# Attention of the next tile in pieces between the FFN matmuls of the present tile

**Trace summary.** One profiled execution on the slowest core, in us unless ns is written; L12 is line 12 of the kernel. 1 busy time (PEld: TensorE's weight loads), 2 busy tenths in 40 slices (PEclk: granted clock), 3 DMA queues, 4 the chain that ended last, 5 costly groups with the idle time before them and its releaser, 6 DMA issues.

```text
span 1350.4 us, 16360 instructions; the slowest of 8 cores (1338.9 to 1350.4 us)
## 1 busy us (share of the span) xinstructions
PE 1163.0 (86%) x5868; PEld 556.7 (41%) x5868; DVE 533.1 (39%) x910; ACT 387.9 (29%) x657; POOL 76.8 (6%) x134
## 2 busy tenths in 40 slices
PE   1657767566577699999999999999999999999996
PEld 0334434333333244444444444444444444444442
DVE  4488888888886212111221222112121222112211
ACT  2246556575664230031032023013003102201300
POOL 2001101111111000000000000000000000000000
PEclk9988877878788799999999999999999999999998
DMA  9535656656552902202201110210220120000000
GB/s 245 172 109 173 217 172 209 212 171 234 168 185 96 223 0 63 94 1 50 75 32 32 66 60 3 91 63 0 63 78 17 34 92 32 1 32 32 1 32 32
DMA packets 66801, 123.66 MB, mean 92 GB/s; under 512 B 38017, under 2 KB 39041, under 8 KB 66706
## 3 DMA queue, kind: packets, MB, share of 16 engines
q1 hardware_dynamic: 50354, 67.65, 17.3%
q0 software_dynamic: 16368, 54.96, 11.2%
HBM read 72.69 MB, written 41.94 MB: 85 GB/s over the span
## 4 chain that ended last, share of the span: by engine, by line
PE 77%; DVE 10%; issue 7%; DMA 4%; ACT 1%; SPq 1%; DVEq 0%; ACTq 0%; POOL 0%; POOLq 0%
PE bank L697 33%; PE bank L716 33%; PE bank L622 7%; DMA wo_s<-woT 3%; DVE bn L489 2%; DVE tern L449 2%; DVE bn L399 1%; PE bank L680 1%; DVE tern L455 1%; DMA xn2T<-xn_d 1%; DVE xr L481 1%; PE bank L624 1%; PE bank L645 1%; PE bank L637 0%; DVE xn L416 0%
## 5 line engine op out<-in xcount | busy, mean ns | idle before, releaser
L697 PE MATMUL bank<-xn2T,w 128*128 128x512 bf16 x2048 | 445.7, 380 | 12.0 <-DMA xn2T<-xn_d 12.0
L716 PE MATMUL bank<-w,r 128*128 128x512 fp8e4 x2048 | 443.3, 379 | 0.0
L387 ACT ACTIVATE r<-bank 128x512 bf16<-128x512 f32 x256 | 152.8, 597 | 686.0 <-PE bank L697 686.0
L697 PEld LDWEIGHTS bank<-xn2T,w 128*128 128x128 bf16 x2048 | 200.9, 98 | 255.7 <-issue 15.7
L716 PEld LDWEIGHTS bank<-w,r 128*128 128x128 bf16 x2048 | 200.4, 98 | 242.0 <-issue 0.6
L572 DVE TENSOR_TENSOR r<-r 128x1024 bf16<-128x1024 bf16 x128 | 88.6, 692 | 352.7 <-ACT r L387 352.7
L587 DVE TENSOR_TENSOR ymul<-bank,srow 128x512 f32<-128x512 f32 x64 | 44.3, 692 | 348.7 <-PE bank L716 348.7
L622 PE MATMUL bank<-wod,xnT 128*128 128x512 bf16 x512 | 143.1, 430 | 17.4 <-DVE xr L481 17.4
L622 PEld LDWEIGHTS bank<-wod,xnT 128*128 128x128 bf16 x512 | 53.8, 109 | 89.4 <-issue 51.4
L309 ACT ACTIVATE junk<-wu 128x1024 bf16<-128x1024 f32 x64 | 67.1, 1048 | 69.3 <-DMA wu<-wfc 42.2
L610 PE MATMUL bank<-xnT,wbt_b 128*128 128x256 bf16 x128 | 29.9, 415 | 61.9 <-ACT xnT L303 61.9
(11 more groups left out here) (72 smaller groups left out, 610.0 us busy)
## 6 DMA issues: line engine op xcount, KB each, us to landing
wu<-wfc SPq DMA_DIRECT2D x32, 512.0 KB, 3.9
x_d<-xr POOLq DMA_DIRECT2D x32, 512.0 KB, 3.4
wu<-wproj SPq DMA_DIRECT2D x32, 512.0 KB, 4.0
xr<-x_d SPq DMA_DIRECT2D x32, 512.0 KB, 3.3
y_out<-xr POOLq DMA_DIRECT2D x32, 512.0 KB, 2.9
xr<-x_in POOLq DMA_DIRECT2D x24, 512.0 KB, 5.4
xn_d<-xn POOLq DMA_DIRECT2D x32, 256.0 KB, 6.2
xr<-x_in SPq DMA_DIRECT2D x8, 512.0 KB, 15.5
```

The lines of the kernel that those rows point to most:

```text
L387: sc.activation(out=r2[:, hc], in_=pW[hc % 2][:], func=AF.Relu).then_inc(a_relu, 1)
L697: last = te.matmul(pW[hc % 2][:], w1[:, hc, dc], xn2T[:, i % 2, dc], start=(dc == 0), stop=(dc == DCH - 1))
L716: last = te.matmul(pO[n % 4][:], r2[:, hc, P * k:P * k + P], w2[:, 4 * half:4 * half + 4, hc], start=(hc == 0), stop=(hc == HCH - 1))
```

**Timings so far.**

| what | before |
|---|---|
| time, median of 3 | 1348.81 us (1348.04 to 1348.85) |
| the profiled execution's own time, its span | 1351.93 us, 1350.4 us |
| TensorE (PE) busy | 1163.0 us, 86% |
| VectorE (DVE) busy | 533.1 us, 39% |
| ScalarE (ACT) busy | 387.9 us, 29% |
| TensorE on the weights of w_fc (two groups of 256 matmuls) | 39.4 + 39.7 us for 32 units |
| mean granted TensorE clock, slowest core | 0.94 |
| DRAM traffic | read 72.69 MB, written 41.94 MB |

**Reference program.**

```python
# x: (16, 2048, 1024), two sequences a core; N = 16 scan states; hidden = 4096
def attn(x):                      # x is layer-normed
    delta = sigmoid(x @ W_t.T + b_t) * 0.99 + 0.01
    Bu = x @ W_b.T + b_b
    h = associative_scan(exp(A * delta), Bu)      # along the sequence
    return (h @ W_c.T + b_c + x * D) @ W_o.T + b_o

def bitlinear(x, w):
    scale = clip(mean(abs(w), axis=1, keepdims=True), 1e-5)
    return x @ (clip(round(w / scale), -1, 1) * scale).T

def ffn(x):                       # x is layer-normed
    h = bitlinear(x, w_fc) + gate * (x @ v.T @ fast_b.T @ u.T)
    return bitlinear(relu(h) ** 2, w_proj)

x = x + attn(layernorm(x))
x = x + ffn(layernorm(x))
```

**Patch.** The order of work changes. First come the 32 units of w_proj, with the attention of tile 0 laid between them; then the 32 units of w_fc, with FFN1 of tile 0 following four units behind, each of its units using the weights made four units earlier. The attention of a tile is cut into 29 positions on each engine. Those of tile 1 begin with FFN1's unit 26 of tile 0 and run into FFN2; those of each later tile run between the 32 FFN1 units of the tile before it. PSUM is shared anew: one bank for transposes and scan inputs (three before), two for attention outputs, three for FFN1, two for weights and FFN2. Rings become 4 subtiles of x for attention, 3 of x1 for FFN, one xn2T buffer (two before), and 11, 7 and then 3 slots for weight units.

```diff
-NU = 64
+NPJ = 32
 NFC = 32
-XRING = 8
-URING = 6
+NU = NPJ + NFC
+NXA = 4
+NXF = 3
+LAG = 4
+LEAD0 = 26
+
+
+def slot(u):
+
+    if u < NPJ:
+        return u % 11
+    if u < NU - 8:
+        return (u - NPJ) % 7
+    return (u - (NU - 8)) % 3
+
+
+SLOT = [slot(u) for u in range(NU)]
+USES = [SLOT[:u].count(SLOT[u]) for u in range(NU)]
+PREV = [max([v for v in range(u) if SLOT[v] == SLOT[u]], default=-1) for u in range(NU)]
...
+    pT = bank[0]
+    pY = bank[1:3]
+    pF = bank[3:6]
+    pO = bank[6:8]
...
+        def load_unit(u):
+            if PREV[u] >= 0:
+                sy.wait_ge(v_tn, PREV[u] + 1)
+            sy.dma_start(out=unit(u), in_=unit_src(u)).then_inc(d_u[SLOT[u]], 16)
+
+        def load_xn2T(i):
+
+            if i:
+                sy.wait_ge(p_fa, HCH * i)
+            for k in range(2):
+                sy.wait_ge(d_x2s[k], 16 * (2 * i + 2))
+            sy.dma_start_transpose(out=xn2T[:],
+                                   in_=xn2_d[4 * i:4 * i + 4].rearrange("s p d -> (s p) d")
+                                   ).then_inc(d_t, 16)
+
+        def load_x1(s):
...
+        for u in range(8, NU):
+            load_unit(u)
+            if u == NPJ + 9:
+                load_xn2T(0)
...
+        def attention(pos, t):
+            a, b = 2 * t, 2 * t + 1
+            if pos == 1:
+                rstd1(a)
+            if pos == 5:
+                evict1(2 * a)
+            if pos == 6:
+                evict1(2 * a + 1)
+                rstd1(b)
+            if pos == 9:
+                scan_in(a)
+            if pos == 10:
+                decay(a)
+            if pos == 11:
+                evict1(2 * b)
+            if pos == 12:
+                evict1(2 * b + 1)
+            if pos == 15:
+                scan_in(b)
+            if pos == 16:
+                decay(b)
+            if pos == 19:
+                rstd2(a)
+            if pos == 21:
+                norm2(2 * a)
+            if pos == 22:
+                norm2(2 * a + 1)
+            if pos == 25:
+                rstd2(b)
+            if pos == 27:
+                norm2(2 * b)
+            if pos == 28:
+                norm2(2 * b + 1)
+
...
+        for u in range(NU):
+            if u >= NPJ + LAG:
+                relu(0, u - NPJ - LAG)
+            if u:
+                evict_w(u - 1)
+            if u < 30:
+                abs_sum(u + 4)
+            elif 32 <= u < NU - 2:
+                abs_sum(u + 2)
+            attention(first_pos(u), 0)
+            attention(u - NPJ - LAG - lead(0), 1)
...
+        def attention(pos, t):
+            a, b = 2 * t, 2 * t + 1
+            if pos == 0:
+                stats1(a)
+            if pos == 2:
+                norm1(a)
+            if pos == 4:
+                stats1(b)
+            if pos == 7:
+                norm1(b)
+            if pos == 9:
+                sigmoid(a)
+            if pos == 11:
+                scan(a)
+            if 14 <= pos < 18:
+                residual(4 * a + pos - 14)
+            if pos == 15:
+                sigmoid(b)
+            if pos == 18:
+                scan(b)
+                stats2(a)
+            if pos == 20:
+                shift2(a)
+            if 20 <= pos < 24:
+                residual(4 * b + pos - 20)
+            if pos == 24:
+                stats2(b)
+            if pos == 26:
+                shift2(b)
+
...
+        for u in range(NU):
+            attention(first_pos(u), 0)
+            attention(u - NPJ - LAG - lead(0), 1)
+            ternary(u)
+            if u == 13 or u == 14:
+                for dc in range(4 * (u - 13), 4 * (u - 13) + 4):
+                    wo_by_d(dc)
+            if u == 15:
+                wo_by_wc(0)
+                wo_by_wc(1)
+            if 28 <= u < 32:
+                gated(2 * (u - 28))
+                gated(2 * (u - 28) + 1)
+            if u >= NPJ + LAG and (u - NPJ - LAG) % 2:
+                square(0, (u - NPJ - LAG) // 2)
+
...
         def transpose1(s):
             te.wait_ge(v_n1, s + 1)
-            if s >= 2:
-                te.wait_ge(a_e1, s - 1)
+            if s % 2:
+                te.wait_ge(a_e1, s)
+            elif s:
+                te.wait_ge(a_z, s // 2)
             for dc in range(DCH):
-                last = te.transpose(b16(pT[s % 2])[:, dc], xn[:, s % 2, dc * P:dc * P + P],
-                                    ident[:])
+                last = te.transpose(b16(pT)[:, dc], xn[:, s % 2, dc * P:dc * P + P], ident[:])
             last.then_inc(p_t1, 1)
...
+        def attention(pos, t):
+            a, b = 2 * t, 2 * t + 1
+            if pos == 4:
+                transpose1(2 * a)
+            if pos == 5:
+                transpose1(2 * a + 1)
+            if pos == 8:
+                scan_in(a)
+            if pos == 10:
+                transpose1(2 * b)
+            if pos == 11:
+                transpose1(2 * b + 1)
+            if 13 <= pos < 17:
+                attention_out(4 * a + pos - 13)
+            if pos == 14:
+                scan_in(b)
+            if 19 <= pos < 23:
+                attention_out(4 * b + pos - 19)
...
+        def ffn1(i, hc):
+            n = HCH * i + hc
+            if hc == 0:
+                te.wait_ge(d_t, 16 * (i + 1))
+            if i == 0:
+                te.wait_ge(a_we, NPJ + 2 * hc + 2)
+            if n >= 3:
+                te.wait_ge(a_relu, n - 2)
+            for dc in range(DCH):
+                last = te.matmul(pF[n % 3][:], w1[:, hc, dc], xn2T[:, dc],
+                                 start=(dc == 0), stop=(dc == DCH - 1))
+            last.then_inc(p_fa, 1)
+
+        def ffn2(i, quarter):
+            n, q = 8 * i + quarter // 4, quarter % 4
+            s, half = divmod(n, 2)
+            if q == 0:
+                if n == 0:
+                    te.wait_ge(v_sr, 2)
+                if n >= 2:
+                    te.wait_ge(v_y, n - 1)
+            for hc in range(8 * q, 8 * q + 8):
+                if n == 8 * i and hc % 2 == 0:
+                    te.wait_ge(v_r2, (HCH // 2) * i + hc // 2 + 1)
+                last = te.matmul(pO[n % 2][:], r2[:, hc, P * (s % 4):P * (s % 4) + P],
+                                 w2[:, 4 * half:4 * half + 4, hc],
+                                 start=(hc == 0), stop=(hc == HCH - 1))
+            if q == 3:
+                last.then_inc(p_fb, 1)
+
...
+        for u in range(NU):
+            if u >= NPJ + LAG:
+                ffn1(0, u - NPJ - LAG)
+            attention(first_pos(u), 0)
+            attention(u - NPJ - LAG - lead(0), 1)
+            weights(u)
...
+            if i:
+                for unit_no in range(HCH):
+                    ffn1(i, unit_no)
+                    if i + 1 < NT:
+                        attention(unit_no, i + 1)
+            for unit_no in range(HCH, 2 * HCH):
+                ffn2(i, unit_no - HCH)
+                if i + 1 < NT:
+                    attention(unit_no - lead(i), i + 1)
...
```

More of the change, by code:

```diff
@@ L188, in build_nc, with first_pos, lead @@
                                    sem("v_y"))
[L190 to L193, removed]
     def we_before(u, half):
[L197 to L201, removed]
-    def sync_program(sy):
[L205 to L208, removed]
+        if u < NPJ:
+            return u - 1
+        if u == NPJ:
+            return NPJ
+        return NPJ + 2 * (u - 1 - NPJ) + half + 1
+    def first_pos(u):
+        return u if u < 13 else u - 3 if 16 <= u < NPJ else -1
+    def lead(i):
+        return LEAD0 if i == 0 else 0
+    def sync_program(sy):
+        def load_unit(u):
[11 more added lines that the diff above has]
+        def load_x1(s):
+            k = s % NXF
+            if s == 0:
+                sy.wait_ge(v_tn, NU)
+            if s >= NXF:
+                sy.wait_ge(d_y[k], 16 * (s // NXF))
+            sy.wait_ge(d_x1s[s % NXA], 16 * (s // NXA + 1))
+            sy.dma_start(out=xf[:, k], in_=x1_d[s]).then_inc(d_x1l[k], 16)
+        for s in range(2):
+            sy.dma_start(out=xa[:, s], in_=x_in[s]).then_inc(d_x0[s], 16)
         for dst, src in [(A_s[:], avec), (bb_s[:], bb16), (bt_s[:], bt16), (gate_s[:], gate16)]:
@@ L211, in sync_program @@
         sy.dma_start(out=dd_s[:], in_=dd8).then_inc(d_dd, 16)
-        for u in range(2, URING):
-            sy.dma_start(out=wu[:, u], in_=unit_src(u)).then_inc(d_u[u], 16)
+        for u in range(4):
+            load_unit(u)
+        for s in range(2, 4):
+            sy.dma_start(out=xa[:, s], in_=x_in[s]).then_inc(d_x0[s], 16)
+        for u in range(4, 8):
+            load_unit(u)
+        sy.dma_start(out=wo_s[:], in_=woT.rearrange("(c p) m -> p c m", p=P)).then_inc(d_wo, 16)
         sy.dma_start(out=wce_s[:], in_=wce.rearrange("(c p) m -> p c m", p=P)).then_inc(d_wce, 16)
-        sy.dma_start(out=wo_s[:], in_=woT.rearrange("(c p) m -> p c m", p=P)).then_inc(d_wo, 16)
@@ L244, in gpsimd_program, with spill, load_x, store_y @@
-    def gpsimd_program(g):
-        g.memset(v_b[:], 0.0)
```

(207 more changed lines are left out.)

480 lines of the change are left out of this document (171 added, 309 removed).

**Effect.** The kernel now needs 0.95% less time.

The changed kernel took 1335.80 us, median of 4 (1334.90 to 1336.94), against 1348.83 us before: a ratio of 0.9905, with a 95% interval of 0.9888 to 0.9922. That is 13 us faster, where 49 us were forecast. In some executions the cores of one die show a lower clock and take longer; all times and ratios here are of executions without that. The profiled execution has a span of 1333.3 us on its slowest core.

A forecast was written before the change was run, and what follows sets the result against it. The first stage, up to about 450 us, was held bounded by chains between engines, VectorE's above all, the second by TensorE alone. w_proj 135, w_fc 165, remaining FFN 840 and seven attention tiles 160 sum to 1300 us, range 1255 to 1340.

The forecast's parts named there:

- 19.5 us of matmuls and 4 us of waits: Attention among FFN matmuls: TensorE's estimated matmul time per tile, plus an allowance for awaiting evictions from a single transpose buffer.
- the prediction's sum: Whole kernel: 135 + 165 + 840 + 160 = 1300 us, the 160 being seven attention tiles.
- 135 us for the w_proj half: Start of kernel: 64 us of VectorE for 32 w_proj units, with first tile's attention, tables, start and a load wait.
- 165 us for the w_fc half: Making w_fc's weights with FFN1 between: some 5 us a unit, with a wait for the first transposing load.
- the weights' own 2.5 us: In each w_fc unit: time for the next weights, started only after ScalarE finishes a relu and half an eviction.
- The way to slower: Attention among FFN1: waits drop TensorE's clock from 1.00 towards 0.79; seven tiles 120 us, total 1420 us; slower 0.08.

**Why the forecast was right in direction and wrong in size.**

**The main cause.** The forecast was 1300 us, 49 less than before; the kernel took 1335.8, 13 less. What the change takes out of the first stage comes back, nearly all of it, on TensorE in the tiles. In the profiled executions the first stage shrank from 450 to 318 us, although 29 FFN1 units (50 us) moved into it, and the rest grew from 900 to 1015 us. Of those 1015 us, TensorE was busy 978: 841 us are FFN (3864 matmuls at 0.2176 us), the other 138 us the matmuls of seven attention tiles; 37 us it stood idle. And the first stage shrank less than forecast, since its first half, in which the units of w_proj are made, took 179 us and not 135.

Three runs, each set against the changed kernel, show where time is lost. Setting the two transposes of a group one position apart gave 28 us; letting ScalarE evict w_fc's weights ahead of the relu gave 20 us; cutting the loads, the waits and a product in the w_proj half gave 17 us, but it leaves out seven eighths of w_o and so is no gain to be had as it stands. They were not tried together, so that they add up to 65 us is not shown.

**What held.** The prediction had TensorE alone bound the tiles and priced the attention of a tile at 19.5 us of matmuls and 4 us of waits. Measured were 19.7 us (138 / 7) and 5.3 us (37 / 7). (Seven times 23.5 us are 164.5; the prediction's sum has 160.) Most of the waits came from where it said, the single transpose bank: 24.4 of the 37 us. With the transposes apart these fell to 1.8 us and the time by 28 us, which is 4 us for each of the seven tiles.

**The step that failed: 135 us for the w_proj half.** It took 179.4 us, from the start to the first w_fc weights. The prediction booked 64 us for VectorE's ternary of the 32 units, and 71 us in one lump for the attention of tile 0, the tables, the start and a wait for units queued behind the 4 MB of w_o. The ternary took 65.1 us, as priced. But VectorE had 45 us of other work and was idle for 69.5 us, 114 us in place of 71. The sum had no term for waits in program order, in which VectorE stands before a step that another engine comes to only now. With the sigmoid, the decay, the scan and the gate products one step apart from what feeds them, the half shortened by 14.0 us; with an eighth of w_o loaded, by 8.3 us; with both, and the product of w_c and w_o cut to an eighth, by 24.9 us, to 154.6 us. So of the causes tried, waits in program order make the larger part of the half's length and loading the smaller. At the end of the kernel it is not so: of the 14.0 us 4 to 6.5 were left there, of the 8.3 us 7 to 8. The rest of the error, some 20 us, stays open, since nothing was tried there. The trace has 19.5 us of waits in three pieces (9.0, 4.8 and 5.7 us) ahead of VectorE's first ternary at 23.3 us.

**A term that erred the other way: 165 us for the w_fc half.** The second half, the making of w_fc's weights with FFN1 of tile 0 in between, took 138.3 us. The prediction summed, for each unit, FFN1's 1.74 us, a relu and half an eviction on ScalarE (1.18 us) and 2.5 us of weights. The mechanism was right: TensorE waits for relu and half an eviction, 1.33 us a unit, and with the eviction ahead of the relu a unit fell from 4.15 to 3.45 us and the time by 20 us. ScalarE took the two in the order of the program: the eviction, ready ahead of the FFN1 unit, began at 240.60 us, behind the relu of 240.11. (The Trainium skill says the same in "Perfetto Trace Analysis", in the section "Tensor Engine Instruction (MATMUL, LD_WEIGHTS)": VectorE and ScalarE are strictly first in, first out. The trace agrees, with the two times just named.) So this order is a choice of the program.

The mis-sized part was the weights' own 2.5 us. It adds the busy times of two groups of matmuls, 39.4 and 39.7 us for 32 units, which alternate and overlap in time, so that most of it is counted twice. In the kernel before, one unit's 16 matmuls lie between the starts of these two lines, 0.89 us apart at full clock (at the lower one, from 202.21 to 203.88 us, it was 1.67):

```profile
209.14 0.22 PE L637 MATMUL bank<-dg,tern 128*128 128x128 bf16 x1
...
210.03 1.89 PE L622 MATMUL bank<-wod,xnT 128*128 128x512 bf16 x8
```

In the changed kernel they take 0.93 us. That the direction came out right was in part luck: had the w_fc half cost the 165 us of the forecast, the time would have been some 1362 us (an estimate, 1335.8 + 26.7), slower than before.

**FFN1 of tile 0 behind the w_fc units.** The prediction moved 28 FFN1 units, 49 us, from the tiles into the w_fc half and counted them there in full, so it expected nothing to be hidden. That held. With FFN1 run behind all 32 units the ratio to the kernel before was 0.9928 (0.9895 to 0.9960), against 0.9905 (0.9888 to 0.9922) with trailing: the same within the measurement. Alone, a unit takes 2.70 us (at a granted clock of 0.50) and FFN1 1.74 us, 4.44 together; interleaved they took 4.15. This part of the change brings nothing that could be measured, and with the eviction first it would bring 20 us.

**The way to slower came, but small.** The fear was that small waits between attention and FFN1 would pull the granted clock towards 0.79, at 17 us a tile. In the stretches of 100 us from 500 to 1300 us it stayed at 0.98 to 1.00. But behind some of the waits for the transpose bank it fell for a few microseconds, as here:

```profile
565.62 0.61 PE L749 MATMUL bank<-ident,xn 128*128 128x128 bf16 x8 [1.97 <-ACT xnT L366]
566.07 5.30 PE L830 MATMUL bank<-xn2T,w 128*128 128x512 bf16 x16
```

Sixteen matmuls took 5.30 us where they take 3.62 at full clock; the granted clock from 566 to 571 us was 0.66, between the two levels of 1.2 and 2.4 GHz. With the transposes apart it was 1.00 in every stretch of 100 us from 320 to 1220 us, and FFN1's matmuls behind the first 317.7 us took 406.7 us in place of 412.7. TensorE's busy time in all fell by 3.8 us. So the clock cost 4 to 6 us, where the prediction's case had 120.

**What to carry to other kernels.**

When work moves into the gaps of a stage that one engine bounds, price it twice: its own time on that engine, and each wait that a shared buffer or another engine's program order puts there. Thirteen waits of 2.0 us at most in seven tiles cost 28 us, and moving one transpose of each pair and its eviction by one position took them away. Where two pieces of work are interleaved to hide one, compare the interleaved unit with the sum of both alone: 4.15 against 4.44 us, both from one trace, says before any further run that little is hidden. And the busy times of two lines whose matmuls alternate must not be added: read from the timeline how long the run of both takes, here 0.89 us and not 2.5.

**What was not expected of the hardware.**

- Two short loads behind one of 4 MB held the load queue for 18 us: the issue of 512 KB of w_c took 10.32 us and that of 4 KB of bias 7.99 us, where the 4 MB load's own issue took 0.62. The 16 DMA engines were 0.95 busy up to 54 us. With 512 KB in place of the 4 MB, w_c's issue took 0.71 us, but that of the bias still 9.12; why is open.
- Granted clocks of 0.70 (between the two levels) and 0.50 (the lower level, 1.2 GHz) came back inside the first stage, in stretches in which TensorE was busy 36.03 of 77.40 and 7.46 of 15.80 us. Eight matmuls of 512 columns took 3.36 us there, at 120.01 us, shortly after TensorE had waited 5.99 us, where they take 1.89 at full clock.
- With FFN1 behind the units, these ran at a granted clock of 0.50 for 86.50 us, and the time still came out level. TensorE's 59.67 busy us and its 26.8 us of waits for evictions, which in turn waited for TensorE, fill that stretch. VectorE was busy for 74.03 us of it, so a higher clock could have saved some 12 us there at most (an estimate, 86.5 less 74.0).
